# A new instruction order, in smaller pieces, on the engines of a fused attention and MLP layer

## The diff under test

Every step on the four lists below is one call of a function. Some functions now do half of what they did, so that the halves can stand apart: `transposed_out`, `queries_out`, `upper_half`, `weight_blocks`, `keys`, `queries`, `values`, `out_projection`, `spread_biases` and the norms and statistics of single rows. `split_2` becomes `upper_2` and `lower_2`. The exponentials are called one by one; each was an instruction of its own before. Of the instructions themselves only the block transpose changes its size: two of 4 heads in place of one of 8.

```diff
-            def weight_blocks(g):
-                dve.wait_ge(p_done, 2 * g + 2)
+            def weight_blocks(g, k):
+                dve.wait_ge(p_done, 2 * g + k + 1)
...
-            def split_2(i):
+            def upper_2(i):
                 dve.wait_ge(n2_done, KT * (i + 1))
...
                 nc.vector.tensor_copy(n2_hi[:, i % 2, :, :], n2_sb[:, :, :]).then_inc(n2_hi_done, 1)
+
+            def lower_2(i):
                 dve.wait_ge(n2_hi_done, i + 1)
...
```

GpSimd's list, from `weights_lo(V)` to `normalise(3, 1)`:

```diff
             weights_lo(V, slice(0, 2))
+            add_out_bias(0)
             lower_half(1)
+            masks(2)
             inv_std(2)
-            add_out_bias(0)
             normalise(0, 0)
-            masks(1)
+            mlp_lower(0)
             normalise(0, 1)
-            inv_std(3)
             lower_half(2)
             normalise(1, 0)
             normalise(1, 1)
-            masks(2)
-            add_out_bias(1)
+            inv_std(3)
+            mlp_lower(1)
             normalise(2, 0)
             normalise(2, 1)
-            mlp_lower(0)
+            mlp_lower(2)
+            masks(3)
+            normalise(3, 0)
             lower_half(3)
-            normalise(3, 0)
             normalise(3, 1)
```

ScalarE's, around the exponentials of graphs 5 and 6 and the first Gelus:

```diff
-            exps(5, 5, 8)
+            exps(5, 5, 6)
+            exps(5, 6, 7)
+            exps(5, 7, 8)
+            n2_out(0)
             exps(6, 0, 1)
             exps(6, 1, 2)
+            exps(6, 2, 3)
             heads_out(1)
-            n2_out(0)
...
             gelu(0, 3)
-            n2_out(1)
             gelu(0, 4)
             gelu(0, 5)
+            n2_out(1)
+            gelu(0, 6)
             heads_out(2)
-            gelu(0, 6)
```

VectorE's, at graphs 0 and 1 and at graphs 6 and 7:

```diff
+            variances(2)
+            upper_half(1, [0])
+            upper_half(1, [1])
             scores_out(0, 0)
-            variances(2)
             scores_out(0, 1)
+            mlp_upper(0)
+            mlp_upper(1)
+            mlp_upper(2)
+            row_norm(4)
             reciprocals(0, 0)
             scores_out(1, 0)
-            mlp_upper(0)
-            pair_stats(3)
+            row_norm(5)
+            values_out(0)
             reciprocals(0, 1)
-            pair_norm(2)
-            values_out(0)
-            variances(3)
             scores_out(1, 1)
...
             scores_out(6, 0)
             scores_out(6, 1)
-            weight_blocks(5)
+            reciprocals(5, 1)
+            upper_2(0)
+            weight_blocks(5, 0)
+            lower_2(0)
+            weight_blocks(5, 1)
+            values_out(3)
             scores_out(7, 0)
-            split_2(0)
-            mlp_upper(4)
-            reciprocals(6, 0)
             scores_out(7, 1)
```

TensorE's, from the third transposed weights to the first `down` steps:

```diff
             weights_transposed(3, 0)
-            keys(3)
+            values(2, [1])
+            queries(3, [0])
+            queries(3, [1])
             weights_transposed(3, 1)
-            queries(3)
-            values(3)
+            keys(3, [0])
+            keys(3, [1])
             scores(3)
+            transposed_2(0)
+            values(3, [0])
             weighted_values(1)
-            transposed_2(0)
-            out_projection(1)
+            values(3, [1])
+            out_projection(1, 0)
+            out_projection(1, 1)
             up(0, 0)
             up(0, 1)
             up(0, 2)
             up(0, 3)
-            transposed_2(1)
             down(0, 0)
             down(0, 1)
+            down(0, 2)
+            transposed_2(1)
+            down(0, 3)
             weighted_values(2)
-            down(0, 2)
-            down(0, 3)
-            out_projection(2)
+            down(0, 4)
+            down(0, 5)
+            out_projection(2, 0)
+            out_projection(2, 1)
             up(1, 0)
```

More of the change, by code:

```diff
@@ L407, in _ @@
             normalise(1, 1)
-            masks(2)
-            add_out_bias(1)
+            inv_std(3)
+            mlp_lower(1)
             normalise(2, 0)
             normalise(2, 1)
-            mlp_lower(0)
+            mlp_lower(2)
+            masks(3)
+            normalise(3, 0)
             lower_half(3)
-            normalise(3, 0)
             normalise(3, 1)
-            mlp_lower(1)
             normalise(4, 0)
+            inv_std2(0)
             normalise(4, 1)
-            inv_std2(0)
-            masks(3)
+            mlp_lower(3)
             normalise(5, 0)
             normalise(5, 1)
-            mlp_lower(2)
-            mlp_lower(3)
+            add_out_bias(1)
             mlp_lower(4)
+            mlp_lower(5)
             normalise(6, 0)
             normalise(6, 1)
+            mlp_lower(6)
             inv_std2(1)
-            mlp_lower(5)
             normalise(7, 0)
             normalise(7, 1)
-            mlp_lower(6)
+            add_mlp_bias(0)
             add_out_bias(2)
             add_out_bias(3)
+            add_mlp_bias(1)
             mlp_lower(7)
             inv_std2(2)
-            add_mlp_bias(0)
+            add_mlp_bias(2)
             inv_std2(3)
-            add_mlp_bias(1)
-            add_mlp_bias(2)
             add_mlp_bias(3)
@@ L465, in transposed_out @@
                 act.wait_ge(lo_done, KT * i)
-                for k in range(KT):
+                for k in ks:
                     nc.scalar.activation(nt_sb[:, k, :], t_ps(i, k), ACT.Identity,
@@ L486, in keys_out, with queries_out @@
                                          bias=bias_cols[:, K, k:k + 1]).then_inc(k_out, 1)
-            def queries_out(i):
+            def queries_out(i, ks):
                 act.wait_ge(q_mm, KT * (i + 1))
-                for k in range(KT):
+                for k in ks:
                     nc.scalar.activation(q_sb[:, i, k, :], q_ps(i, k), ACT.Identity,
@@ L545, in _ @@
             keys_out(0, [1])
-            weights_hi(V)
-            transposed_out(1)
+            transposed_out(1, [0])
+            transposed_out(1, [1])
             exps(0, 0, 1)
[L549 to L554, removed]
-            weights_out(0)
-            exps(1, 4, 8)
-            exps(2, 0, 7)
+            exps(0, 1, 2)
+            exps(0, 2, 3)
+            exps(0, 3, 4)
@@ new lines, in _ @@
+            exps(0, 4, 5)
+            keys_out(1, [0])
+            exps(0, 5, 6)
+            exps(0, 6, 7)
+            keys_out(1, [1])
+            exps(0, 7, 8)
+            exps(1, 0, 1)
+            queries_out(1, [0])
+            exps(1, 1, 2)
+            exps(1, 2, 3)
+            transposed_out(2, [0])
+            queries_out(1, [1])
+            exps(1, 3, 4)
+            transposed_out(2, [1])
+            weights_out(0)
+            exps(1, 4, 5)
+            exps(1, 5, 6)
+            exps(1, 6, 7)
@@ L558, in _ @@
+            exps(1, 7, 8)
+            exps(2, 0, 1)
+            exps(2, 1, 2)
+            exps(2, 2, 3)
+            exps(2, 3, 4)
             weights_out(1)
-            queries_out(2)
+            exps(2, 4, 5)
+            exps(2, 5, 6)
+            exps(2, 6, 7)
             exps(2, 7, 8)
+            queries_out(2, [0])
+            keys_out(2, [0])
+            queries_out(2, [1])
             exps(3, 0, 1)
-            keys_out(2)
-            exps(3, 1, 3)
-            transposed_out(3)
+            keys_out(2, [1])
@@ L565, in _ @@
+            exps(3, 1, 2)
+            exps(3, 2, 3)
+            exps(3, 3, 4)
             heads_out(0)
-            exps(3, 3, 8)
-            exps(4, 0, 6)
-            weights_out(3)
-            exps(4, 6, 8)
-            keys_out(3)
-            exps(5, 0, 3)
+            exps(3, 4, 5)
+            exps(3, 5, 6)
+            exps(3, 6, 7)
+            transposed_out(3, [0])
+            transposed_out(3, [1])
+            exps(3, 7, 8)
+            exps(4, 0, 1)
+            exps(4, 1, 2)
@@ L572, in _ @@
+            exps(4, 2, 3)
+            exps(4, 3, 4)
+            exps(4, 4, 5)
+            weights_out(3)
+            exps(4, 5, 6)
+            exps(4, 6, 7)
+            exps(4, 7, 8)
+            exps(5, 0, 1)
+            queries_out(3, [0])
+            exps(5, 1, 2)
+            exps(5, 2, 3)
+            keys_out(3, [0])
+            keys_out(3, [1])
+            queries_out(3, [1])
             exps(5, 3, 4)
-            queries_out(3)
             exps(5, 4, 5)
-            exps(5, 5, 8)
+            exps(5, 5, 6)
@@ L576, in _ @@
+            exps(5, 6, 7)
+            exps(5, 7, 8)
+            n2_out(0)
             exps(6, 0, 1)
             exps(6, 1, 2)
+            exps(6, 2, 3)
             heads_out(1)
-            n2_out(0)
-            exps(6, 2, 8)
-            exps(7, 0, 7)
+            exps(6, 3, 4)
+            exps(6, 4, 5)
+            exps(6, 5, 6)
+            exps(6, 6, 7)
+            exps(6, 7, 8)
+            exps(7, 0, 1)
+            exps(7, 1, 2)
+            exps(7, 2, 3)
+            exps(7, 3, 4)
@@ L582, in _ @@
+            exps(7, 4, 5)
+            exps(7, 5, 6)
+            exps(7, 6, 7)
             exps(7, 7, 8)
@@ L598, in _ @@
             n2_out(2)
-            nc.scalar.activation(early[:, 1:2], ident[:, 0:1], ACT.Gelu)
```

(219 more changed lines are left out.)

71 lines of the change are left out of this document (41 added, 30 removed).

## The computation

```python
nx = _layernorm(x, ln1_g, ln1_b)
q = (nx @ Wq + bq).reshape(B, S, HEADS, HEAD_DIM)      # S = 128, HEADS = 8, HEAD_DIM = 32
k = (nx @ Wk + bk).reshape(B, S, HEADS, HEAD_DIM)
v = (nx @ Wv + bv).reshape(B, S, HEADS, HEAD_DIM)
scores = jnp.einsum('bqhd,bkhd->bhqk', q, k) / np.sqrt(HEAD_DIM)
attn = jax.nn.softmax(jnp.where(adj_mask[:, None, :, :], scores, NEG), axis=-1)
out = jnp.einsum('bhqk,bkhd->bqhd', attn, v).reshape(B, S, H)
x = x + out @ Wo + bo
nx = _layernorm(x, ln2_g, ln2_b)
return x + jax.nn.gelu(nx @ W1 + b1, approximate=False) @ W2 + b2      # W1: 256 x 1024
```

## Where the time went without the edit

| what | value |
|---|---|
| time, median of 3 | 106.89 us (106.61 to 106.9) |
| the profiled execution's own time | 106.34 us |
| its span on the slowest core | 104.6 us (the cores: 103.0 to 104.6) |
| TensorE matmuls, busy | 96.7 us, 93%, 902 instructions |
| VectorE busy | 78.5 us, 75%, 287 instructions |
| ScalarE busy | 72.6 us, 69%, 238 instructions |
| GpSimd busy | 53.7 us, 51%, 66 instructions |
| the 64 exponentials (L498) | 25.0 us, mean 410 ns, and 64 reads of the sums |
| the chain that ended last | PE 67%, ACT 22%, DMA 3% |

### Profiler output for the unedited kernel

How to read it: one execution, slowest core, us unless ns; L and a number is a source line. 1 busy time by engine, 2 the same in 40 slices (tenths; PEclk the granted TensorE clock), 3 DMA queues, 4 the chain that set the end, 5 groups by cost and what they waited for, 6 DMA issues and landing times.

```text
span 104.6 us, 2712 instructions; the slowest of 8 cores (103.0 to 104.6 us)
## 1 busy us (share of the span) xinstructions
PE 96.7 (93%) x902; PEld 89.9 (86%) x902; DVE 78.5 (75%) x287; ACT 72.6 (69%) x238; POOL 53.7 (51%) x66
## 2 busy tenths in 40 slices
PE   4999999999889999677999999999999999999990
PEld 4958989969769999457998899998999999999990
DVE  0388489999898999899799999967456976373511
ACT  3435549999999999899999237767812685776300
POOL 3118059979997996966909697710005840000000
PEclk9996799999999999999999999999999999999998
DMA  2799998000003341426952245950300000002202
GB/s 64 207 289 230 318 253 291 17 3 0 0 6 154 107 132 60 161 119 145 228 116 96 108 161 122 200 123 2 103 6 0 0 0 0 6 0 100 79 21 100
DMA packets 8659, 10.80 MB, mean 103 GB/s; under 512 B 963, under 2 KB 7750, under 8 KB 8646
## 3 DMA queue, kind: packets, MB, share of 16 engines
q1 hardware_dynamic: 8230, 10.24, 33.8%
q10 hardware_dynamic: 416, 0.39, 1.1%
HBM read 6.96 MB, written 3.67 MB: 102 GB/s over the span
## 4 chain that ended last, share of the span: by engine, by line
PE 67%; ACT 22%; DMA 3%; issue 2%; DVE 2%; POOL 1%; DVEq 0%; POOLq 0%
PE bank L1099 22%; PE bank L1118 22%; ACT pw L498 15%; PE bank L1063 5%; PE bank L964 4%; DMA xs<-in_x 3%; PE bank L970 2%; PE bank L1053 2%; PE bank L928 2%; ACT nt_sb L467 2%; PE bank L1075 2%; ACT pT L506 1%; ACT q_sb L491 1%; ACT k_sb L485 1%; PE bank L1020 1%
## 5 line engine op out<-in xcount | busy, mean ns | idle before, releaser
L498 ACT ACTIVATE pw<-pw,min_z 128x128 f32<-128x128 f32 x64 | 25.0, 410 | 1.2 <-DVE min_z L689 1.2
L769 DVE TENSOR_TENSOR h_lo<-h_sb,h_hi 128x256 fp32r<-128x256 f32 x32 | 15.2, 489 | 6.0 <-ACT h_sb L535 5.9
L1099 PE MATMUL bank<-n_hi,mlp_hi 128*128 128x256 f32 x64 | 18.5, 289 | 1.4 <-issue 1.4
L1118 PE MATMUL bank<-mlp_hi,h_hi 128*128 128x256 f32 x64 | 18.6, 291 | 0.0
L1118 PE MATMUL bank<-mlp_lo,h_hi 128*128 128x256 f32 x64 | 18.1, 283 | 0.0
L1099 PE MATMUL bank<-n_hi,mlp_lo 128*128 128x256 f32 x64 | 18.1, 283 | 0.0
L1099 PE MATMUL bank<-n_lo,mlp_hi 128*128 128x256 f32 x64 | 18.1, 283 | 0.0
L1118 PE MATMUL bank<-mlp_hi,h_lo 128*128 128x256 f32 x64 | 18.1, 283 | 0.0
L357 POOL TENSOR_TENSOR pw<-pw,rinv 128x512 f32<-128x512 f32 x16 | 17.4, 1100 | 0.9 <-DVE rinv L697 0.8
L689 DVE CUSTOM_DVE_ANT_0 pw<-bank,mask_add 128x128 f32<-128x128 f32 x64 | 14.5, 282 | 0.2
L1099 PEld LDWEIGHTS bank<-n_hi,mlp_hi 128*128 128x128 f32 x64 | 12.3, 192 | 2.0 <-issue 1.9
(11 more groups left out here) (89 smaller groups left out, 229.3 us busy)
## 6 DMA issues: line engine op xcount, KB each, us to landing
exchange<-blocks SPq DMA_DIRECT2D x5, 512.0 KB, 3.3
pT<-exchange SPq DMA_DIRECT2D x20, 128.0 KB, 4.6
mlp_raw<-in_w SPq DMA_DIRECT2D x2, 1024.0 KB, 11.1
xs<-in_x SPq DMA_DIRECT2D x3, 256.0 KB, 6.7
out<-xs SPq DMA_DIRECT2D x3, 256.0 KB, 2.2
qkv_raw<-in_wk ACTq DMA_DIRECT2D x1, 256.0 KB, 3.2
qkv_raw<-in_wq SPq DMA_DIRECT2D x1, 256.0 KB, 4.5
qkv_raw<-in_wv SPq DMA_DIRECT2D x1, 256.0 KB, 5.1
```

What stands on the lines that cost most here:

```text
L498: nc.scalar.activation(pw[:, u, h, :], pw[:, u, h, :], ACT.Exp, bias=min_z[:, u, h:h + 1], scale=-1.0, accum_out=sums[:, u, h:h + 1]).then ...
L769: nc.vector.tensor_tensor(h_lo[:, n % HB, :], h_sb[:, n % 2, :], h_hi[:, n % HB, :].bitcast(FP32), ALU.subtract).then_inc(h_lo_done, 1)
L1099: mm = nc.tensor.matmul(up_ps(i, f), a[:, k, outs], b[:, i % 2, k, :], start=(n == 0), stop=(n == len(terms) - 1))
L1118: mm = nc.tensor.matmul(y_ps(i, j), a[:, n % HB, toks], b[:, f, :], start=(f == 0 and u == 0 and (j == 0 or i == PAIRS - 1)), stop=(f == F ...
```

## Forecast, written ahead of the run

The prediction took TensorE to bound the kernel from 47.66 us on and ScalarE to set the pace before. It summed -0.6 + 0.4 - 0.3 = -0.5 us off 106.9 to 106.4 us, range 104.9 to 108.2.

## On the chip

Change in run time: -0.79%.

The changed kernel took 105.69 us (median of 14 runs, 105.17 to 106.35), the kernel before 106.69 us beside it (median of 14). Ratios here are formed from fast runs alone, which leaves out executions in a slower state of the chip, such as one of the kernel before at 110.65 us. The ratio is 0.9921, with a 95% interval of 0.9899 to 0.9943: 0.85 us faster. Measured again later, the ratio was 0.9898 (0.984 to 0.9956).

What follows compares the result with a forecast made beforehand.

Steps and rivals of the forecast that it cites:

- -0.2 us up to the first MLP product: Before up(0, 0): 0.6 us gained on the way in, less 0.4 us lost to ScalarE starving.
- -0.3 us behind it: After up(0, 0): earlier downs, reordered downs and earlier lower weight halves fill small holes, some 0.3 us gained.
- the 1.36 us of idle: TensorE's wait for the split of n2 after the out-projection; 1.36 us should go, with n2_out(0) and its split earlier.
- a wait of 0.5 us: ScalarE's wait at heads_out(1), which partly repays its delay by one exponential (0.39 us) and n2_out(0) (0.9 us).
- up(0, 0) gains 0.6 us: At the first MLP product: idle removed, less the later out-projection, nets an earlier start of about 0.6 us.
- ScalarE starves for 0.4 us: Three mlp_upper casts, 0.42 to 0.78 us each, before reciprocals and scores of graphs 0 and 1 cost about 0.4 us.
- the feared way to a slower kernel: Casts and earlier mlp_lower pieces (1.3 us each) starve the exponentials twice or more, giving 107.9 us; chance of slower 0.32.
- the split transposes add six instructions: On VectorE: six more instructions from splitting the transposes, under 0.3 us in all and off the path.
- hands back part: At down(0, 0), sooner after up(0, 3): TensorE waits for the first split, returning part of the gain; no separate size.
- filled holes: Behind down(0, 0): reordered downs and earlier lower halves of the MLP weights fill small holes of some 0.3 us.

Runs made afterwards that it cites:

- The way into the MLP alone: Kernel before, with n2_out(0), heads_out(1), transposed_2(0) and split_2(0) placed as the changed kernel's way to the first MLP product: ratio 1.0104 (1.0032 to 1.0176).
- the middle of the order alone: Kernel before, with every engine in the changed order from the first scores to up(0, 3) only: ratio 1.0322 (1.0263 to 1.038).
- the end alone: Kernel before up to up(0, 3) on every engine, with the changed order behind it: ratio 1.0105 (1.0053 to 1.0158).
- the old way into the MLP put back: Changed kernel, with n2_out(0) back behind heads_out(1) and pair 0's splits of n2 later: ratio 1.0192 (1.0141 to 1.0243) to the kernel before.

## Review

### Why the forecast of 106.4 us was near, and where its sum was not

The main cause of the gain is the new order of the steps, apart from the place of one product. With this product, of a bias row and with one row to sum over (K = 1), put back ahead of the warm-up (products whose results nobody reads), cores fell to half clock again, and the changed kernel still took only 0.9944 of the time before (0.9911 to 0.9978), about 0.6 us less. The one stretch that the order made shorter is the way from the first exponential to the first MLP product: 32.04 us before, 31.47 after, on cores at full clock and cores with a fall alike. The second cause is that no core falls to half clock at the start any more. With that product put back, the fall returned on 12 of 88 cores, and the ratio was 0.9944 instead of 0.9921.

Where the order's net gain lies is not fully found. In the two profiles the start and the MLP stage lost 0.35 and 0.22 us again, so on cores at full clock nothing net is left of the 0.57 us. Over many runs such cores did span 0.3 us less: 103.66 against 103.95 us, and 103.59 against 103.91 with the bias product put back. The profile before shows no wait of TensorE for the exchanged softmax weights; the kernel before with only that product moved shows 0.2 to 0.5 us on five cores. So part of the net gain may be fewer late exchanges. That is not shown, as the other executions of the kernel before were not traced.

The forecast was near partly by luck. It added up -0.2 us up to the first MLP product and -0.3 us behind it. Measured, these were -0.57 and +0.22 us, and the start, which was not in the sum, added 0.35 us on cores at full clock. The clock, which was not in the sum either, brought the total back near it. Step by step:

- Forecast: the 1.36 us of idle between the out-projection and up(0, 0), the first MLP product, go. They went, on every core.
- Forecast: the out-projection starts later by one exponential and n2_out, less a wait of 0.5 us, so up(0, 0) gains 0.6 us. The mechanism was right, the size too small. On core 6, from the start of graph 5's last exponential (40.36 us before, 41.06 after), up(0, 0) came after 5.89 us before and 4.82 after, a gain of 1.07 us. The step missed two things. The first MLP product now starts while the out-projection drains, at 45.88 us and 1.61 us behind its start, where the forecast took its full 1.97 us. And the wait that was repaid was 0.67 us (the exponential that started at 40.36 us takes 0.39, the next started at 41.42), so the out-projection came 0.64 us later and not 0.8.
- Forecast: ScalarE starves for 0.4 us behind three casts of the MLP weights that now stand early on VectorE. The size came out and the mechanism did not. On core 6, from the start of the first exponential to that of graph 5's last it took 26.13 us before and 26.56 after: 0.43 us more. But ScalarE lost this ahead of copies of TensorE's results, 0.24 us of it before it copied transposed weights (the exponential at 24.73 us takes its 0.39 us, then ScalarE waits):

```profile
24.73 0.40 ACT L498 ACTIVATE pw<-pw,min_z 128x128 f32<-128x128 f32 x1
25.03 0.20 ACT L498 ACTIVATION_READ_ACCUMULATOR pw<-pw,min_z 128x1 f32 x1
25.36 0.60 ACT L506 ACTIVATE pT<-bank 128x512 f32<-128x512 f32 x1
```

On core 3 alone of the eight did an exponential itself wait for scores in that stretch, 0.27 us at 19 us. So the 0.4 us were right by luck. GpSimd's earlier `mlp_lower` pieces, the feared way to a slower kernel, did not starve the exponentials either.

- Forecast: the split transposes add six instructions on VectorE. They add five (287 and 292 on the pages of the slowest cores).
- Forecast: TensorE waits for the first split of h ahead of down(0, 0) and hands back part, and filled holes bring 0.3 us. No core waited for a split of h. The stretch behind up(0, 0) grew by 0.22 us, from 54.14 to 54.36 us. On four cores it shows a wait of 0.2 to 0.3 us for the last lower piece of W2, which GpSimd makes behind four bias additions, and on three a wait of 0.4 us for exchanged weights. So a term of -0.3 us came out as +0.2 us.
- The forecast left the start out of its sum. It lost 0.35 us between the first transposes and the first exponential on cores at full clock, and won the clock. In the kernel before, 94 of 304 cores had a low mean clock; the profile has two of them, at 0.50 from about 8.5 to 11.8 us. They reached their first exponential 1.35 us later than the others. As the time is that of the slowest of eight cores, such a core carried it in 28 of 38 runs.

In the rows of the fall the granted clock read 0.50 on one core and 1.00 on another at the same busy time of TensorE (2.50 of 2.50 us). The Trainium skill ("TensorE: Matmul & The Clock Gate", "What's actually happening") says that the gate has two levels, 1.2 and 2.4 GHz, and sets them by how busy TensorE has lately been. The levels agree with these rows. The fall itself is not explained by them: from 6 to 8 us TensorE was busy for 1.86 us on the core that fell and 1.93 us on the one that did not. What went ahead of the fall was a stretch of K = 1 products, 6.8 to 8.4 us on core 6, which did not fall. Which feature of that stretch sets it off was not tried: the same stretch left six of eight cores at full clock in the profile before.

The two causes do not add up from parts. The way into the MLP alone, in the old order, made the kernel 1.04% slower, the bias product alone 0.17% faster (its interval includes no change), the middle of the order alone 3.2% slower and the end alone 1.05% slower. Each brought waits that the whole change does not have: for the lower quarter of W1 (0.9 us), for a norm and splits of h (1.3 and 1.2 us), for casts of W2 ahead of a bank's release (1.7 us). With the old way into the MLP put back in the changed kernel, the first MLP product waited 2.6 us and the kernel took 1.0192 of the time before. How the gain divides is therefore only bounded: about 0.6 us for the order and 0.25 to 0.5 us for the clock, both with intervals that overlap.

### What to carry to other kernels

Read the granted clock core by core before costing a re-ordering: on eight cores a fall that hits three in ten sits in most runs' time, and a step that looks free, such as a K = 1 product beside the warm-up, can decide it. In a schedule with fixed lists, an order is worth what its partners on the other engines allow, so test it by taking it out of the finished kernel as well as by putting it into the old one. When a product waits, check the end times of all its inputs: the named releaser ended 0.65 us before the first MLP product started, the input it really waited for 0.10 us before. And check a term that came out right in the trace too: the 0.4 us of this forecast were there, in another place.

### What the runs showed of the hardware that was not expected

VectorE's instructions with two inputs in SBUF can stretch while GpSimd works on wide tiles. A split of h (128 x 256) took 0.38 to 0.43 us alone and up to 1.5 us beside GpSimd, in every profile; three in a row took 4.35 us with the middle of the order alone. With the old way into the MLP put back, the split of n2 took 1.63 us instead of 0.69. The Trainium skill ("SBUF — State Buffer", "SBUF: two separate sides") says that VectorE and GpSimd share a port pair that one of them holds for a whole instruction, when VectorE has two inputs in SBUF and GpSimd reads SBUF too. The trace agrees: each of the three splits started when 1.20 to 1.23 us of a GpSimd instruction were left, ended 0.28 us behind that instruction's end, and lost 1.1 us against a split alone.

A 2.6 us pause of TensorE at 46 us was followed by about 3 us at 0.50 on six of eight cores; the pause of 1.36 us at the same place in the profile before, by none.
